# A layer norm, attention and quantized feed-forward kernel on eight cores: 24 weight pieces summed in the first stage, every normed row transposed on TensorE, the attention output transposed by DMA, groups reordered

## The chip, the cores and the metric

The kernel runs on the eight cores of one Trainium2 chip, all with the same program and no exchange between them. Core c takes batch c/2 and one half of its 4096 positions as queries; its keys are all 4096 positions, its own half first. The time is that of the slowest core, in device microseconds. Granted TensorE clock is a share of full speed (1.0 is 2.4 GHz, 0.5 is 1.2 GHz).

## The reference

```python
xn = layernorm(x)                                   # x: [4, 4096, 1024], fp32
q, k, v = xn @ Wq.T + bq, xn @ Wk.T + bk, xn @ Wv.T + bv
q = q * t + rotate_every_two(q) * t                 # t: a table of sines and cosines
k = k * t + rotate_every_two(k) * t
attn = softmax(q @ k.T / sqrt(512)) @ v
h = layernorm(xn) * gamma + beta
h = gelu(qlinear(h, w1, b1))                        # 1024 -> 4096
ffn = qlinear(h, w2, b2)                            # 4096 -> 1024
out = x + attn + ffn
# qlinear: each row is scaled by 127 / max|row| and rounded, the weight by
# 1 / mean|w|, rounded and clipped to -1, 0, 1; the product is divided by both
```

The weight's scale needs the mean of |w| over the whole of w1 and w2. So each of their 64 pieces (128 x 1024, 512 KB) is loaded twice: once to be summed, once to be rounded.

## The kernel before, in words

A core has 32 rows of tiles of 128 positions as keys; the first 16 are its queries as well.

**First stage.** Positions are worked in eight groups of four rows (`POS`, the order; groups of `OWN_POS` hold queries too). For each row VectorE takes statistics (`row_stats`), ScalarE writes the normed row to `big1` in bf16 (`apply`), and the row is transposed into `xnT`: rows 0 to 7 and the first two of each later group on TensorE (`xn_transposes`, a PSUM bank each of two, copied out by ScalarE in `xnT_evict`), the other two by DMA (`transpose_x`, SyncE). TensorE then makes `product(u)`, u from 0 to 95: eight matmuls of 128x512 into one of six banks, eight products a group for the keys (weight `wk`) and eight more where the group holds queries (`wq`). VectorE adds the bias and multiplies by the table (`key_evict`); keys stay in `big0`, queries go to HBM. The tables `STATS`, `NORM_AT`, `APPLY_AT` and `TRANS_AT` say behind which product each step of a row stands in its engine's program.

**Second stage, tiles 0 to 15.** The normed rows serve as values; Wv is applied to the result. TensorE's loop `i` makes, in this order: `front(i+1, 0..3)` with `out_transposes(i-1)` after the second (eight 128x128 transposes of the attention output `ob`), `second(i, 0)`, `out_product(i-1)` (16 matmuls of `obT` by `wv`), then `front(i+1, 4)`, `second(i, 1)`, `front(i+1, 5)`, `second(i, 2)` and so on to `second(i, 7)`. `front` is a score product of 8 matmuls into one of four banks (`FB`); `second` is 8 matmuls of the transposed probabilities `pt` into the two banks `OB`. VectorE evicts each score product with its maximum (`score_evict`), ScalarE takes the exponential of a tile only after the maximum of all eight (`exp`), SyncE transposes each of the eight chunks by DMA (`transpose`). ScalarE evicts the attention output (`out_evict`), VectorE copies its transposes out of PSUM into `obT`, and adds the bias to the output product (`xr`, c == 4). All engines work in program order.

**Weights.** GpSimd loads through four staging buffers: the eight pieces of Wv, which it casts itself; then the 64 pieces to be summed, 13 in each of tiles 1 to 5, even ones summed by ScalarE and odd ones by VectorE (`abs_sum`); then the 64 again, rounded by VectorE in tiles 6 to 13 in three passes (`quantize`), one in nearly every step c, and stored to HBM as fp8. A buffer is loaded again as soon as it is free.

**Third stage, tiles 16 to 31.** The feed-forward part has the same loop: `front` takes w1 and `second` w2, with scores and exponentials replaced by hidden values and GELU. w1 is loaded into the key memory as tile 15's score products free it, w2 likewise.

## Time and profile before

| | us |
|---|---|
| median of 3 runs | 1330.76 (1242.11 to 1340.33) |
| profiled execution | 1234.93 |
| its span on core 6, the slowest | 1233.2 |
| spans of the other cores | 1207.8 to 1228.4 |
| TensorE busy on core 6 | 1149.2 (93%) |
| VectorE, ScalarE, GpSimd busy | 689.4, 416.3, 307.4 |
| mean granted clock, core 6 | 0.975 |

The span runs from the first to the last instruction of a core. Busy time is what the profile records of an engine; a busy TensorE may still be at the lower clock. Each wait is put down to the engine or DMA whose event ended it.

### The profile page before, as it was taken

How to read it: one execution, taken by the hardware profiler on the slowest of the kernel's cores; microseconds unless marked ns; L12 is line 12 of the kernel's file. 1: busy time of each engine (PE TensorE's matmuls, PEld its weight loads, DVE VectorE, ACT ScalarE, POOL GpSimd, SP SyncE). 2: the span in 40 equal slices, each digit the busy share in tenths (PEclk: the TensorE clock that was granted, in tenths of full speed). 3: DMA queues.
4: the chain of work that ended last, by engine and by line, in shares of the span. 5: the costliest groups of instructions: out<-in, count | busy, mean ns of one | idle time of the engine just before them, and what ended most of it. 6: DMA issues, size and time to landing. Idle time of an engine off the chain costs nothing.

```text
span 1233.2 us, 18293 instructions; the slowest of 8 cores (1207.8 to 1233.2 us)
## 1 busy us (share of the span) xinstructions
PE 1149.2 (93%) x5410; PEld 523.8 (42%) x5410; DVE 689.4 (56%) x1386; ACT 416.3 (34%) x705; POOL 307.4 (25%) x373
## 2 busy tenths in 40 slices
PE   4799999899989989979999988799999999999998
PEld 2344444344434434434444433344444444444443
DVE  3567664244434457667777633356655565666662
ACT  2224230234444222222222222344444445544441
POOL 3300001312212112222323241133322332233310
PEclk9989999999999999989999998999999999999999
DMA  9949624969999978999899696934444454455543
GB/s 291 324 124 258 190 83 115 236 140 259 253 233 258 244 162 218 201 193 228 224 214 211 173 222 133 229 96 124 116 116 133 112 150 128 120 123 118 116 118 96
DMA packets 222865, 218.33 MB, mean 177 GB/s; under 512 B 176544, under 2 KB 176544, under 8 KB 222768
## 3 DMA queue, kind: packets, MB, share of 16 engines
q1 hardware_dynamic: 188016, 94.42, 35.9%
q0 software_dynamic: 34464, 121.69, 35.6%
q10 hardware_dynamic: 288, 1.05, 0.3%
q8 instruction: 45, 0.74, 0.3%
q14 instruction: 52, 0.43, 0.1%
HBM read 146.84 MB, written 29.36 MB: 143 GB/s over the span
## 4 chain that ended last, share of the span: by engine, by line
PE 68%; DMA 14%; DVE 6%; issue 5%; ACT 3%; SPq 2%; DVEq 0%; POOL 0%; ACTq 0%; POOLq 0%
PE pb L580 26%; PE pb L573 25%; PE pb L531 13%; DMA stg<-w_c 6%; PE pb L619 2%; DMA w1q_sp<-stg 2%; SPq L383 2%; ACT pr L1020 2%; DMA tin<-stg 1%; DMA w2q_sp<-stg 1%; DVE fb L792 1%; DVE stg L879 1%; DVE stg L874 1%; DMA pt<-pr 1%; DMA stg<-x_keys 1%
## 5 line engine op out<-in xcount | busy, mean ns | idle before, releaser
L580 PE MATMUL pb<-big,pt 128*128 128x512 bf16 (+1 forms) x2048 | 472.3, 382 | 16.7 <-DMA pt<-pr 14.9
L573 PE MATMUL pb<-big,tin 128*128 128x512 bf16 (+1 forms) x2048 | 478.7, 384 | 1.6 <-DMA tin<-stg 1.6
L580 PEld LDWEIGHTS pb<-big,pt 128*128 128x128 bf16 x2048 | 200.8, 98 | 263.2 <-issue 25.1
L573 PEld LDWEIGHTS pb<-big,tin 128*128 128x128 bf16 x2048 | 202.4, 99 | 247.0 <-issue 15.2
L1020 ACT ACTIVATE pr<-fb,st 128x512 bf16<-128x512 f32 x128 | 90.5, 708 | 258.3 <-DVE st L800 248.6
L814 DVE SCALAR_TENSOR_TENSOR fb<-pb,st,big 128x512 f32<-128x512 f32 x128 | 95.7, 749 | 122.6 <-PE pb L573 119.7
L792 DVE TENSOR_SCALAR_CACHE_REDUCE fb<-pb 128x512 f32<-128x512 f32 x128 | 87.7, 686 | 109.8 <-PE pb L573 98.7
L439 POOL DMA_DIRECT2D stg<-w_c x128 | 68.5, 536 | 308.1 <-DVE stg L879 135.5
L1044 ACT ACTIVATE fb<-fb 128x512 f32<-128x512 f32 x128 | 80.2, 628 | 175.6 <-DVE fb L814 174.1
L531 PE MATMUL pb<-xnT,wk 128*128 128x512 bf16 x512 | 115.9, 387 | 2.5 <-ACT xnT L984 2.5
L1039 ACT ACTIVATE pr<-fb,st 128x512 f16<-128x512 f32 x128 | 92.0, 800 | 28.3 <-DVE st L836 28.3
L823 DVE TENSOR_REDUCE mx<-fb 128x1 f32<-128x512 f32 x128 | 86.8, 678 | 18.9 <-ACT fb L1044 17.4
L477 POOL TENSOR_TENSOR stg<-stg 128x1024 f32<-128x1024 f32 x16 | 37.6, 2351 | 174.3 <-ACT stg L1058 172.4
L531 PEld LDWEIGHTS pb<-xnT,wk 128*128 128x128 bf16 x512 | 50.5, 99 | 64.3 <-issue 7.9
L682 DVE SCALAR_TENSOR_TENSOR big<-pb,bk,tab 128x512 bf16<-128x512 f32 x64 | 47.7, 745 | 53.2 <-PE pb L531 53.2
L1052 ACT ACTIVATE stg<-stg 128x1024 bf16<-128x1024 f32 x32 | 33.8, 1055 | 100.9 <-DMA stg<-w_c 100.6
L619 PE MATMUL pb<-wv,obT 128*128 128x512 bf16 x256 | 59.5, 387 | 8.4 <-DVE obT L923 8.4
L842 DVE TENSOR_SCALAR pr<-pr 128x512 bf16<-128x512 f16 x128 | 37.4, 304 | 47.8 <-ACT pr L1039 47.7
L884 DVE TENSOR_SCALAR stg<-stg 128x1024 fp8e4<-128x1024 bf16 x64 | 44.4, 694 | 34.5 <-DMA w1q_sp<-stg 15.8
L869 DVE TENSOR_REDUCE wsum<-stg 128x1 f32<-128x1024 f32 x32 | 38.9, 1217 | 43.3 <-DMA stg<-w_c 43.3
L531 PE MATMUL pb<-xnT,big 128*128 128x512 bf16 x256 | 56.9, 379 | 0.0
L879 DVE TENSOR_SCALAR stg<-stg 128x1024 bf16<-128x1024 f32 x64 | 44.4, 694 | 12.2 <-DVE stg L874 12.1
(84 smaller groups left out, 702.1 us busy)
## 6 DMA issues: line engine op xcount, KB each, us to landing
stg<-w_c POOLq DMA_DIRECT2D x128, 512.0 KB, 6.5
x<-x_keys SPq DMA_DIRECT2D x30, 512.0 KB, 6.2
tab<-rope_c SPq DMA_DIRECT2D x32, 256.0 KB, 4.1
partial<-xr SPq DMA_DIRECT2D x16, 512.0 KB, 5.8
stg<-x_keys POOLq DMA_DIRECT2D x16, 512.0 KB, 5.9
xr<-partial POOLq DMA_DIRECT2D x16, 512.0 KB, 4.0
big<-x_keys POOLq DMA_DIRECT2D x16, 512.0 KB, 5.1
out<-xr SPq DMA_DIRECT2D x15, 512.0 KB, 2.8
```

The lines of the kernel that those rows point to most:

```text
L439: e.dma_start(out=wst[u % 4], in_=src).then_inc(p_ws[u % 4], 16)
L531: mm = e.matmul(PB[u % 6][:], w[:, pi * 1024 + dj * 128:pi * 1024 + (dj + 1) * 128], xnT[p % 2][:, dj * 512:(dj + 1) * 512], start=(dj == ...
L573: mm = e.matmul(FB[k % 4][:], tin[t % 2][:, j * 128:(j + 1) * 128], (big0[:, c * 4096 + j * 512:c * 4096 + (j + 1) * 512] if t < 16 else w ...
L580: return e.matmul(OB[h][:], pt[:, c * 512 + s * 128:c * 512 + (s + 1) * 128], (big1[:, c * 4096 + s * 1024 + h * 512:c * 4096 + s * 1024 + ...
L619: mm = e.matmul(VB[h][:], obT[:, j * 128:(j + 1) * 128], wv[:, j * 1024 + h * 512:j * 1024 + (h + 1) * 512], start=(j == 0), stop=(j == 7))
L792: e.tensor_scalar(out=fb[:, c * 512:(c + 1) * 512], in0=FB[k % 4][:], scalar1=1.0, scalar2=-3.0e38, op0=ALU.mult, op1=ALU.max, accum_out=m ...
L814: e.scalar_tensor_tensor(out=fb[:, c * 512:(c + 1) * 512], in0=FB[k % 4][:], scalar=stc(RQ + t - 16), in1=b1s[c], op0=ALU.mult, op1=ALU.ad ...
L823: e.reduce_max(mx8[:, c:c + 1], fb[:, c * 512:(c + 1) * 512], axis=AX.X, apply_absolute_value=True).then_inc(p_hm, 1)
L879: e.tensor_scalar(out=wob, in0=wst[u % 4], scalar1=-MAGIC32, scalar2=-1.0, op0=ALU.add, op1=ALU.max).then_inc(p_q2, 1)
L1020: e.activation(out=pr[:, c * 512:(c + 1) * 512], in_=fb[:, c * 512:(c + 1) * 512], func=AF.Exp, scale=SCORE_SCALE, bias=stc(EB + t % 2), a ...
L1039: e.activation(out=prh[:, c * 512:(c + 1) * 512], in_=fb[:, c * 512:(c + 1) * 512], func=AF.Identity, scale=stc(SX2 + t % 2), bias=stc(MAG ...
L1044: e.activation(out=fb[:, c * 512:(c + 1) * 512], in_=fb[:, c * 512:(c + 1) * 512], func=AF.Gelu).then_inc(p_ge, 1)
```

## The change

It moves work between engines and in time; the arithmetic is the same.

- **Rows 4k+2 and 4k+3** of groups 2 to 7 are transposed on TensorE as well (24 DMA transposes less, 96 transposes more), and `TRANS_AT` gets 12 more entries.
- **The order of the first stage**: the first three products are made in halves of 256 positions; query products 0 to 3 of group 0, key products 0 to 3 of group 1, query products 4 to 7 and key products 4 to 7 follow each other. Rows 4 to 7 are loaded behind two query weights instead of eight. Four of the rope tables are loaded by GpSimd.
- **24 pieces summed early** (`EARLY`): ScalarE loads and sums them in the first stage, ten in a spare buffer, 14 in that buffer and four row buffers. Of the other 40, four are summed in tile 0 and nine in each of tiles 1 to 4.
- **Gates**: Wv's loads wait for tile 0's last chunk transpose; each tile's pieces wait until the tile's attention output is transposed (`p_obt`). In a tile VectorE sums after score evictions 4 to 7, and rounds two pieces after eviction 4, one after 5, one after 6 and four after 7. Rounding takes tiles 5 to 12. w1's first four loads wait for `p_obt` of tile 14's loop.
- **The attention output** is transposed by two DMA transposes on SyncE behind the tile's eight chunks. `out_transposes` and VectorE's copy are gone; `out_product` stands one `front` and one `second` later.
- **Third stage**: odd tiles from 17 on accumulate in `VB` instead of `OB`.

```diff
-TRANS_AT = {15: (4, 5, 6, 7), 26: (8,), 28: (9,), 34: (12,), 37: (13,), 48: (16,), 51: (17,), 58: (20,), 61: (21,),
+TRANS_AT = {9: (4, 5), 11: (6, 7), 28: (8,), 29: (9,), 30: (10,), 31: (11,), 36: (12,), 37: (13,), 38: (14,), 39: (15,),
...
+EARLY = 24
+EARLY_LOAD = [28 + 4 * m for m in range(10)] + [69 + (3 * m) // 2 for m in range(14)]
+EARLY_SUM = [31 + 4 * m for m in range(10)] + [74 + (3 * m) // 2 for m in range(14)]
+ABS_TILE = (4, 9, 9, 9, 9)
+ABS_SLOT = {4: 1, 5: 1, 6: 1, 7: 2}
+QUANT_TILES = range(5, 13)
+QUANT_SLOT = {4: 2, 5: 1, 6: 1, 7: 4}
...
@@ SyncE, tile i
                     for c in range(8):
                         transpose(i, c)
+                    if 1 <= i <= 16:
+                        t = i - 1
+                        e.wait_ge(p_oa, 2 * t + 2)
+                        if t:
+                            e.wait_ge(p_wvm, 2 * t)
+                        for h in range(2):
+                            e.dma_start_transpose(
+                                out=obT[:, h * 512:(h + 1) * 512].rearrange("p (s q) -> p s q", s=4),
+                                in_=ob[:, h * 512:(h + 1) * 512]).then_inc(p_obt, 16)
@@ GpSimd
+                e.wait_ge(p_tr[7], 16)
+                for m in range(4):
+                    load_piece(m)
+                for m in range(8):
+                    e.wait_ge(p_ws[m % 4], 16 * (m // 4 + 1))
+                    e.tensor_copy(wv[:, m * 1024:(m + 1) * 1024], wst[m % 4]).then_inc(p_wvc, 1)
+                    load_piece(m + 4)
+                for i in range(1, 5):
+                    e.wait_ge(p_obt, 32 * i)
+                    for k in range(abs_first(i), abs_first(i + 1)):
+                        load_piece(abs_load(k))
+                for i in QUANT_TILES:
+                    e.wait_ge(p_obt, 32 * i)
+                    k0 = 8 * (i - 5)
+                    for k in range(k0, k0 + 4):
+                        load_piece(quant_load(k))
+                    for k in range(k0, k0 + 8):
+                        if k + 4 < k0 + 8:
+                            load_piece(quant_load(k + 4))
+                        spill_piece(k)
...
+                e.wait_ge(p_obt, 32 * 14)
                 for c in range(4):
                     load_w1(c)
@@ TensorE, first stage
+                xn_transposes(0)
+                xn_transposes(1)
+                e.wait_ge(a_xnT, 2)
+                product(0, slice(0, 256))
+                product(1, slice(0, 256))
+                xn_transposes(2)
+                xn_transposes(3)
+                product(2, slice(0, 256))
...
@@ TensorE, tile i
-                    front(i + 1, 0)
-                    front(i + 1, 1)
-                    if 1 <= i <= 16:
-                        out_transposes(i - 1)
...
-                        if c == 0 and 1 <= i <= 16:
+                        if c == 1 and 1 <= i <= 16:
                             out_product(i - 1)
```

Three places show what moves. In the listings `fb,mx<-pb` is a score eviction, `wsum<-stg` the sum of a piece, `st<-mx` and `st<-st` behind it the row's maximum and the exponentials' bias.

VectorE in the loop of tile 0, where the scores of tile 1 are evicted. Before:

```order
L792 TENSOR_SCALAR fb,mx<-pb 128x512 [waits p_front_bank_done,p_probs_made,p_score_max_made]
L792 TENSOR_SCALAR fb,mx<-pb 128x512 [waits p_front_bank_done,p_probs_made] x5
L861 TENSOR_REDUCE st<-lp 128x1 [waits p_probs_made]
L863 RECIPROCAL st<-st 128x1 [waits p_l_step]
L792 TENSOR_SCALAR fb,mx<-pb 128x512 [waits p_front_bank_done,p_probs_made]
L935 TENSOR_TENSOR bb<-bb,xr 128x1024 [waits p_bias_loaded]
L792 TENSOR_SCALAR fb,mx<-pb 128x512 [waits p_front_bank_done,p_probs_made]
L798 TENSOR_REDUCE st<-mx 128x1 [waits p_front_bank_evicted]
L800 TENSOR_SCALAR st<-st 128x1 [waits p_score_max_made]
```

After:

```order
L863 TENSOR_SCALAR fb,mx<-pb 128x512 [waits p_front_bank_done,p_probs_made,p_score_max_made]
L863 TENSOR_SCALAR fb,mx<-pb 128x512 [waits p_front_bank_done,p_probs_made] x4
L941 TENSOR_REDUCE wsum<-stg 128x1 [waits p_stage_loaded1]
L863 TENSOR_SCALAR fb,mx<-pb 128x512 [waits p_front_bank_done,p_probs_made]
L933 TENSOR_REDUCE st<-lp 128x1 [waits p_probs_made]
L935 RECIPROCAL st<-st 128x1 [waits p_l_step]
L941 TENSOR_REDUCE wsum<-stg 128x1 [waits p_stage_loaded3]
L863 TENSOR_SCALAR fb,mx<-pb 128x512 [waits p_front_bank_done,p_probs_made]
L1001 TENSOR_TENSOR bb<-bb,xr 128x1024 [waits p_bias_loaded]
L863 TENSOR_SCALAR fb,mx<-pb 128x512 [waits p_front_bank_done,p_probs_made]
L869 TENSOR_REDUCE st<-mx 128x1 [waits p_front_bank_evicted]
```

Two sums, each waiting for a staged piece, stand after the fifth and the sixth eviction, where none stood.

VectorE in a rounding tile; a piece is rounded by three `stg<-stg` rows. Before, a part of the loop from the fourth eviction on:

```order
L792 TENSOR_SCALAR fb,mx<-pb 128x512 [waits p_front_bank_done,p_probs_made]
L874 TENSOR_SCALAR stg<-stg,st 128x1024 [waits p_stage_loaded2]
L879 TENSOR_SCALAR stg<-stg 128x1024 [waits p_w_rounded,p_w_quantized]
L884 TENSOR_SCALAR stg<-stg 128x1024 [waits p_w_clipped,p_w_spilled0]
L910 TENSOR_TENSOR xr<-pb,bb 128x512 [waits p_rows_stored1,p_wv_bank_done]
L910 TENSOR_TENSOR xr<-pb,bb 128x512 [waits p_wv_bank_done]
L792 TENSOR_SCALAR fb,mx<-pb 128x512 [waits p_front_bank_done,p_probs_made]
L874 TENSOR_SCALAR stg<-stg,st 128x1024 [waits p_stage_loaded3]
L879 TENSOR_SCALAR stg<-stg 128x1024 [waits p_w_rounded,p_w_quantized]
L884 TENSOR_SCALAR stg<-stg 128x1024 [waits p_w_clipped,p_w_spilled1]
L792 TENSOR_SCALAR fb,mx<-pb 128x512 [waits p_front_bank_done,p_probs_made]
L861 TENSOR_REDUCE st<-lp 128x1 [waits p_probs_made]
```

After, from the sixth eviction on:

```order
L863 TENSOR_SCALAR fb,mx<-pb 128x512 [waits p_front_bank_done,p_probs_made]
L933 TENSOR_REDUCE st<-lp 128x1 [waits p_probs_made]
L935 RECIPROCAL st<-st 128x1 [waits p_l_step]
L946 TENSOR_SCALAR stg<-stg,st 128x1024 [waits p_stage_loaded2]
L951 TENSOR_SCALAR stg<-stg 128x1024 [waits p_w_rounded,p_w_quantized]
L956 TENSOR_SCALAR stg<-stg 128x1024 [waits p_w_clipped,p_w_spilled0]
L863 TENSOR_SCALAR fb,mx<-pb 128x512 [waits p_front_bank_done,p_probs_made]
L946 TENSOR_SCALAR stg<-stg,st 128x1024 [waits p_stage_loaded3]
L951 TENSOR_SCALAR stg<-stg 128x1024 [waits p_w_rounded,p_w_quantized]
L956 TENSOR_SCALAR stg<-stg 128x1024 [waits p_w_clipped,p_w_spilled1]
L863 TENSOR_SCALAR fb,mx<-pb 128x512 [waits p_front_bank_done,p_probs_made]
L869 TENSOR_REDUCE st<-mx 128x1 [waits p_front_bank_evicted]
```

The pieces were spread one to an eviction; now two stand ahead of the sixth eviction (not shown), one behind it, one behind the seventh, and four behind the maximum.

TensorE in a tile of the second stage. Before, from the second score product on:

```order
L573 MATMUL pb<-big,tin 128x512 [waits p_front_bank_evicted]
L573 MATMUL pb<-big,tin 128x512 x7
L608 MATMUL pb<-identb,ob 128x128 [waits p_attention_out_evicted,p_wv_bank_evicted]
L608 MATMUL pb<-identb,ob 128x128 x7
L573 MATMUL pb<-big,tin 128x512 [waits p_front_bank_evicted]
L573 MATMUL pb<-big,tin 128x512 x7
L573 MATMUL pb<-big,tin 128x512 [waits p_front_bank_evicted]
L573 MATMUL pb<-big,tin 128x512 x7
L580 MATMUL pb<-big,pt 128x512 [waits p_chunk_transposed0,p_attention_out_evicted]
L580 MATMUL pb<-big,pt 128x512 x7
L619 MATMUL pb<-wv,obT 128x512 [waits p_attention_outT_evicted]
L619 MATMUL pb<-wv,obT 128x512 x15
```

After, from the first second product on:

```order
L659 MATMUL pb<-big,pt 128x512 [waits p_chunk_transposed0,p_attention_out_evicted]
L659 MATMUL pb<-big,pt 128x512 x7
L652 MATMUL pb<-big,tin 128x512 [waits p_front_bank_evicted]
L652 MATMUL pb<-big,tin 128x512 x7
L659 MATMUL pb<-big,pt 128x512 [waits p_chunk_transposed1]
L659 MATMUL pb<-big,pt 128x512 x7
L692 MATMUL pb<-wv,obT 128x512 [waits p_attention_out_transposed,p_wv_bank_evicted]
L692 MATMUL pb<-wv,obT 128x512 x15
```

The transposes of `ob` are gone, and the product of `obT` stands behind one more score product and one more second product; it waits for the DMA's semaphore instead of VectorE's copy.

## Rows read from the trace of the kernel before

**Rows 1.** The cores: span and mean granted TensorE clock.
```profile
core 6: 1233.2 us, clock 0.975
```

**Rows 2.** Busy us by window: PE, PEld, DVE, ACT, POOL, clock, DMA, GB/s.
```profile
700.00:750.00 50.00, 42.41 (x182) 17.79 (x180) 12.99 (x35) 15.35 (x36) 16.28 (x24) 0.88 1.03 198
...
900.00:950.00 50.00, 50.00 (x233) 22.70 (x232) 31.96 (x67) 25.28 (x35) 17.31 (x12) 1.00 0.47 122
```

**Rows 3.** TensorE's waits: line, releaser, us in total, times, longest.
```profile
PE pb L608 <- ACT ob L1033: 25.9, 9, 7.9
...
PE pb L545 <- ACT big L975: 19.6, 3, 15.3
...
PE pb L580 <- DMA pt<-pr: 14.9, 6, 4.3
```

**Rows 4.** Chain of waits, first stage: start us, us, what.
```profile
86.16 0.45 PE pb L545 x8
...
101.32 5.18 PE pb L531 x24
```

**Rows 5.** Timeline of tile 1: start, us, engine, line, operation, count, [idle before].
```profile
254.59 0.72 ACT L1020 ACTIVATE pr<-fb,st 128x512 bf16<-128x512 f32 x1 [21.64 <-DVE st L800]
...
255.54 11.66 SPq L383 DMA_TRANSPOSE pt<-pr  x8
...
268.85 3.62 PE L619 MATMUL pb<-wv,obT 128*128 128x512 bf16 x16
```

**Rows 6.** TensorE's timeline where the first stage stands still.
```profile
61.68 1.93 PE L545 MATMUL pb<-identb,big 128*128 128x128 bf16 x16 [4.58 <-ACT xnT L984]
...
64.85 16.13 PE L531 MATMUL pb<-xnT,wk 128*128 128x512 bf16 x64 [1.25 <-ACT xnT L984]
```

**Rows 7.** GpSimd's timeline: casts of the third and sixth query weight.
```profile
32.90 1.04 POOL L429 CAST big<-big 128x1024 bf16<-128x1024 f32 x1 [0.27 <-DMA big<-wq_c]
...
38.96 1.04 POOL L429 CAST big<-big 128x1024 bf16<-128x1024 f32 x1 [1.63 <-DMA big<-wq_c]
```

**Rows 8.** The page's groups: busy us, mean ns of one, idle before.
```profile
L792 DVE TENSOR_SCALAR_CACHE_REDUCE fb<-pb 128x512 f32<-128x512 f32 x128 | 87.7, 686 | 109.8 <-PE pb L573 98.7
...
L1052 ACT ACTIVATE stg<-stg 128x1024 bf16<-128x1024 f32 x32 | 33.8, 1055 | 100.9 <-DMA stg<-w_c 100.6
```

**Rows 9.** Timeline, start of the second stage: TensorE, then GpSimd.
```profile
210.50 20.88 PE L573 MATMUL pb<-big,tin 128*128 128x512 bf16 x96
...
211.27 2.15 POOL L439 DMA_DIRECT2D stg<-wv_c  x4 [26.78 <-PE pb L531]
...
215.38 1.04 POOL L451 CAST wv<-stg 128x1024 bf16<-128x1024 f32 x1 [0.91 <-DMA stg<-wv_c]
...
227.73 0.53 POOL L439 DMA_DIRECT2D stg<-w_c  x1 [0.56 <-POOL wv L451]
```

**Rows 10.** SyncE's transposes pt<-pr, landing, from 1000 us and in tile 14.
```profile
DMA to landing us min/median/max: 2.4/2.4/2.5
...
DMA to landing us min/median/max: 2.4/18.8/24.7
```

**Rows 11.** TensorE's timeline: output transposes in tiles 6 and 14.
```profile
438.28 1.01 PE L608 MATMUL pb<-identb,ob 128*128 128x128 bf16 x8 [5.69 <-ACT ob L1033]
...
709.68 0.61 PE L608 MATMUL pb<-identb,ob 128*128 128x128 bf16 x8
```

**Rows 12.** VectorE's timeline: additions of an output row; one piece rounded.
```profile
274.05 1.28 DVE L910 TENSOR_TENSOR xr<-pb,bb 128x512 f32<-128x512 f32 x2
...
700.86 0.75 DVE L874 TENSOR_SCALAR stg<-stg,st 128x1024 f32<-128x1024 f32 x1
...
702.65 0.69 DVE L884 TENSOR_SCALAR stg<-stg 128x1024 fp8e4<-128x1024 bf16 x1 [0.17 <-DVE stg L879]
```

**Rows 13.** Chain of waits near 734 us: start us, us, what.
```profile
733.69 17.72 DMA tin<-stg
```

**Rows 14.** TensorE's timeline, tile 16.
```profile
803.22 5.24 PE L619 MATMUL pb<-wv,obT 128*128 128x512 bf16 x16 [8.45 <-DVE obT L923]
```

More of the change, by code:

```diff
@@ L90, in applied @@
 def applied(n):
-    return n + 1 if n < 2 else n - 1
+    return n + 1 if n < 3 else n
 def build_nc():
@@ L192, in build_nc @@
         FB, OB, VB = pb[0:4], pb[4:6], pb[6:8]
+        early = [x[0], x[1], x[2], x[3], pad]
         prh = pr.bitcast(F16)
@@ L284, in build_nc, with slot_range, abs_first, abs_of @@
         p_cx = sem("p_ffn_row_centred")
-        def abs_chunks(i, c):
-            if not 1 <= i <= 5:
+        def slot_range(first, slots, count, c):
+            a = min(sum(slots.get(j, 0) for j in range(c)), count)
+            b = min(sum(slots.get(j, 0) for j in range(c + 1)), count)
+            return range(first + a, first + b)
+        def abs_first(i):
+            return EARLY + sum(ABS_TILE[:i])
+        def abs_of(i, own_parity):
+            if not 0 <= i < 5:
                 return []
-            k0 = 13 * (i - 1) + sum(ABS_STEP[:c])
-            return [k for k in range(k0, k0 + ABS_STEP[c]) if k < 64]
-        def quant_step(i):
-            return QUANT_STEP.get(i, (1,) * 8) if 6 <= i <= 13 else (0,) * 8
+            return [k for k in range(abs_first(i), abs_first(i + 1)) if k % 2 == own_parity]
+        def dve_abs(i, c):
+            ks = abs_of(i, 1)
+            return [ks[m] for m in slot_range(0, ABS_SLOT, len(ks), c)]
         def quant_chunks(i, c):
-            k0 = sum(sum(quant_step(j)) for j in range(6, i)) + sum(quant_step(i)[:c])
-            return range(k0, k0 + quant_step(i)[c])
+            return slot_range(8 * (i - 5), QUANT_SLOT, 8, c) if i in QUANT_TILES else ()
+        def abs_load(k):
+            return 8 + k - EARLY
+        def quant_load(k):
+            return 48 + k
         with nc.Block("layer") as blk:
@@ new lines, in _ @@
+                for pi in range(4):
+                    cast_wq(pi)
+                second_tab(0)
+                second_tab(1)
+                for pi in range(4, 8):
+                    cast_wq(pi)
+                for b in range(2):
+                    second_tab(2 + b)
+                    spill_q(0, b)
+                for b in range(2, 4):
+                    spill_q(0, b)
+                for o in range(1, 4):
+                    for b in range(4):
+                        spill_q(o, b)
@@ L443, in _ @@
                 e.wait_ge(a_mm, 96)
-                for u in range(4):
-                    stage(u)
                 e.dma_start(out=bb[:], in_=d["bv_bc"]).then_inc(p_bb, 16)
@@ L517, in _, with product @@
             def _(e):
-                def product(u):
-                    p, s = UNITS[u]
-                    pi, own = s % 8, s >= 8
+                def product(u, part=slice(0, 512)):
+                    p, own, pi = UNITS[u]
                     if u >= 6:
@@ L665, in key_evict @@
                 def key_evict(u):
[L666 to L667 removed]
+                    p, own, pi = UNITS[u]
                     if u == 0:
@@ L990, in _, with early_slot, early_turn, early_load @@
                 e.activation(out=stc(WARM + 1), in_=stc(WARM), func=AF.Sqrt)
+                def early_slot(k):
+                    return 4 if k < 10 else (k - 10) % 5
+                def early_turn(k):
+                    return sum(early_slot(j) == early_slot(k) for j in range(k + 1))
+                def early_load(k):
+                    if early_turn(k) > 1:
+                        e.wait_ge(p_abA, max(j for j in range(k) if early_slot(j) == early_slot(k)) + 1)
+                    elif k >= 10:
+                        e.wait_ge(a_xn, applied(27))
+                    e.dma_start(out=early[early_slot(k)][:], in_=wsrc(k)).then_inc(a_es[early_slot(k)], 16)
+                def early_sum(k):
+                    piece = early[early_slot(k)]
+                    e.wait_ge(a_es[early_slot(k)], 16 * early_turn(k))
+                    e.activation(out=piece[:], in_=piece[:], func=AF.Abs, accum_out=wsum[:, k:k + 1]).then_inc(p_abA, 1)
                 norm_sqrt(0)
@@ L1006, in _ @@
                         apply(n, batch_of(n))
-                    for n in TRANS_AT.get(u, ()):
-                        xnT_evict(n)
+                    if u > 11:
+                        for n in TRANS_AT.get(u, ()):
+                            xnT_evict(n)
+                    for k in range(EARLY):
+                        if EARLY_SUM[k] == u:
+                            early_sum(k)
+                    for k in range(EARLY):
+                        if EARLY_LOAD[k] == u:
+                            early_load(k)
                     if u == 82:
```

294 lines of the change are left out of this document (143 added, 151 removed).

## The prediction

> **What bounds the kernel now.** I read the cores first: all times below are of core 6, the slowest [rows 1]. Then the windows: from 900 us on TensorE is busy without a gap, while the fifty microseconds from 700 hold 42.4 us of it at a granted clock of 0.88 and a DMA share of 1.03 [rows 2]. Then the list of waits: TensorE lost 25.9 us on ScalarE's eviction of the attention output, 19.6 us on normed rows in the first stage and 14.9 us on transposed probabilities [rows 3]; 8.45 us more once, on the copy of the transposed output [rows 14]. TensorE at its 2.4 GHz level does 24 matmuls in 5.18 us, so a product of eight takes 1.73 us, and eight 128x128 transposes take 0.45 us [rows 4]. A steady tile of the second stage is 64 + 64 + 16 matmuls, 31.1 us, and 0.45 us more with the transposes that go. So the kernel is TensorE's, and what can be won are its stalls.
>
> I call T(i) the end of the last score product of tile i. After T(i) come four second products of tile i-1 (6.9 us) and four score products of tile i+1 (6.9 us). The exponentials of tile i start 1.6 us after T(i): in tile 1 at 254.59, with T(1) at about 253.0, which is the output product's 268.85 less 9 products and 0.45 us [rows 5]. SyncE takes 11.7 us for the eight transposes behind them in that tile [rows 5].
>
> **First stage.** Before, product 16 starts at 64.85, with 4.58 us the last of its waits, and 64 matmuls then take 16.13 us instead of 13.9, since the clock had fallen to 1.2 GHz in the gap [rows 6]; so the sixteen products and eight rows count as done at about 67.1. After, rows 4 to 7 are loaded behind two query weights instead of eight, and their statistics stand at products 7 to 9. I let x4 to x7 land about where the third to sixth query weight landed, 33 to 39 us [rows 7], which gives a wait of 3.7 us for row 4, 1.6 us for row 7 and twelve products done at 50.9; four more make 57.8, with some slow matmuls 58.5. Gain 8.6 us. Half-width products at the start give about 3 us of that. Against it: twelve more rows on TensorE at 0.45 us, 5.4 us; and ahead of products 32, 40 and 88 the group's last row is transposed at the last moment, so ScalarE's copy of about 1.2 us is open, 3.6 us. The early sums cost ScalarE 24 x 1.24 us (1.055 and an accumulator read) [rows 8], about 30 us; from product 72 to 93 I count 37 us of work in 38 us, which costs about 0.7 us. The net is +1 us, bounded by -5 (no waits for rows 4 to 7) and +6 (ScalarE held up by loads of 6 to 10 us).
>
> TensorE's 0.45 us for eight blocks is 56 ns each [rows 4]. The Trainium skill, "TensorE: Matmul & The Clock Gate", Part 4: PE-mode transpose, gives about 275 ns for one in a kernel; by that the 96 added here would cost 26 us and the 128 removed in the second stage would return 35 us. The trace does not agree, and the sum goes by 56 ns.
>
> **The first two tiles of the second stage.** Here I see the largest loss. Before, the weight pieces load from 211.3 [rows 9], beside tile 0's transposes. After, GpSimd waits for tile 0's last transpose. With T(0) at 224.5 (eight products from 210.5 [rows 9]), the exponentials at 225.9 (the table load is done earlier) and a transpose every 1.41 us that is 239.2. From the first load to the first cast are 4.1 us, and GpSimd then paces 2.13 us a piece; the tenth load is issued 16.5 us after the first [rows 9]. So the piece that VectorE sums after its fifth eviction of tile 1 lands at 259.9. VectorE arrives there at 235.6 (T(0), four score products, a second product, a score product, an eviction) and works in order: evictions 6 to 8 of tile 1, the row maximum and the exponentials are behind it, and behind the second sum (piece 27, 264). The exponentials of tile 1 start at 268.7 instead of 246.7. TensorE has four score banks and stops at 253.8. The first output product needs the transposed output: 16 us after the exponentials, 284.8. Before it started at 268.85 [rows 5]; with 3.45 us of work that now stands ahead of it and a slow clock after a gap of 7 us (about 1.9), the loss is 14 us. It is +10 if the pieces land faster, +17 if slower.
>
> The 16 us: 0.95 from exponential to the first issue, nine further issues at 1.41 (11.3 for eight in a quiet tile), 2.4 from issue to landing when the DMA engines are quiet, as from 1000 us on [rows 5, 10]. The output product stands 19 us after T(i), the transposed output comes at 1.6 + 16 = 17.6. So the wait of 25.9 us [rows 3] isn't removed but moved; its slack was 1.7 us before (10.35 against 8.6) and is 1.5 now.
>
> A page speaks against this edit: the Trainium skill, "VectorE: DVE Perf Modes", The three transpose paths, has 1309 ns for a 128x128 block by DMA against 390 on TensorE. By that the eight blocks would take 10.5 us in place of 3.8, and each tile would be 6.7 us longer. The trace disagrees: four blocks are issued every 1.19 us and land in 2.4 us [rows 10].
>
> **Tiles 1 to 4, nine pieces each.** Loads start when the output is transposed (g). Four buffers, 4.1 us to the first and 1.6 us more for each: ScalarE's last sum ends at g + 16.3 to 17.3, and the next exponentials may start at g + 13.6 without loss. That is 2.7 to 3.7 us late against 1.5 of slack, some 1.9 us a tile with the clock. Before, these four tiles took 137.8 us (284.4 to 422.2, from the starts of the output product and of the transposes [rows 5, 11]); after 4 x 33 = 132. Gain 6 us; 0 if loads are slow.
>
> **Rounding, eight tiles.** One piece costs VectorE three passes, 700.86 to 703.34, 2.48 us [rows 12]. After g: 4.2 to the first piece, two pieces 5.0, two additions 1.28, an eviction 0.69 and the softmax sum 0.36, a piece 2.5, an eviction, a piece, an eviction, the maximum 0.4 [rows 8, 12]: 18.4 us with the start of the exponentials. With 16.5 from exponentials to g the loop is 34.9 us, 34.0 at the least, and it is VectorE, the loads and SyncE in one ring; TensorE's 31.1 us hide in it. Before, the eight tiles from 6 on took 34.6 us each (432.6 to 709.7 between the output transposes, net of the wait of 5.69) [rows 11]. So a tile is worth nothing: T(6) to T(15) took 308.8, and after I get 7 x 34.9 plus two quieter ones plus what VectorE waits in tile 14 for the first affine row (its GpSimd work now behind eight DMA issues and g), 313. Cost +4.
>
> **Tiles 15 and 16 and the end.** Before, w1 was loaded into tile 14's transposes (median landing 18.8 us [rows 10]); the feed-forward row's transpose landed 17.7 us late and TensorE's first product of tile 16 started at 751.6 instead of 737.8 (709.68 and 21.2 us of work to T(15), four second products) [rows 11, 13], with 1.8 us slow behind it: 15.5 us. After, w1 starts at g of tile 14 and ends 9 us into tile 15, so about 9 are still lost: gain 6, at best 15. In tile 16 TensorE waited 8.45 us at 803.22 because VectorE's copy stood behind a GELU [rows 14]. That copy is gone, but the output's transposes now stand behind eight chunk transposes that took 18 us with w2 loading: landed near 805. Gain 1, bounds 8 and -4. The last product no longer waits for its bank: 1.8 us gained.
>
> **Sum.** +1 + 14 - 6 + 4 - 6 - 1 - 1.8 = +4 us. Against the profiled execution, 1234.93 us (span 1233.2), that is 1239, a ratio of 1.003. On the median of 1330.76 it is 1335 us.
>
> **Rivals.** *The quiet DMA wins:* gates keep bulk loads out of the transposes, so no stall is left in tiles 1 to 16 but the first: w1 -15, tile 16 -8, rounding at 34.0 (-7), first stage -5, tiles 1 to 4 -8. With +12 of tile 0 that is -25 to -35 us, ratio 0.975, 1298 us. For it: landing of 2.4 us in quiet tiles against 18.8. Against: the ring above has 3.4 us too much without any contention. Chance 0.19.
>
> *The output's transpose is late:* from tile 5 to 12 each microsecond of landing above 2.4 goes into the ring eight times. Pieces rounded behind the row maximum load while the next transposes run. If landings are 5.5 to 7 us in tiles 1 to 16, that is +3 to +4.6 a tile, +40 to +60 in all, ratio 1.04, 1384 us; above 3 us a tile it is slower by over 2%. For it: SyncE took 26.6 us for eight in tile 14's traffic, two more would take 6. Against: most pieces land before. Chance 0.25. The Trainium skill, "DMA: Bandwidth & Descriptors", Queues, rings and completion order, says that each DMA engine takes packets from its rings in turn, which is how loads would stretch these transposes.
>
> *It doesn't act:* VectorE's early sums don't hold the scores, since pieces land by 245; then the +14 is gone, 1220, ratio 0.988. Chance 0.05, within 2% too. The forecast itself has 0.51.
>
> **Range.** The forecast's own terms reach from -20 to +30 us: ratio 0.984 to 1.024. With half of each outer rival, 0.975 to 1.03, 1298 to 1370 on the median. The three runs shown lie from 1242.11 to 1340.33, so a median of three may come from the lower end as well: 1242.11 x 0.983 = 1220. I give 1220 to 1370. Two per cent is about what a measurement of this kernel can tell from no change. Faster by over 2%: 0.18; within: 0.54; slower: 0.28.
>
> **What would show it.** DVE idle ahead of a piece's sum near 236 to 260 and a TensorE gap near 254 and 277; output products waiting for a DMA in most tiles from 2 to 12; rounding tiles of 34 to 36 us; the first stage ending near 211; less idle near 735 to 750. I am wrong if the rounding tiles come out at 31 to 32 us, which would need VectorE's first piece ahead of g, or if the landings of the output's transposes exceed 5 us.

## The result, and the profile after

| | before | after |
|---|---|---|
| median of 4 runs each, us | 1286.43 | 1280.68 |
| profiled execution, us | 1234.93 | 1274.97 |
| span of the slowest core, us | 1233.2 (core 6) | 1273.4 (core 2) |
| ratio | | 1.0349, 95% interval 1.0206 to 1.0493 |

The change makes the kernel 3.5% slower. The two medians stand the other way round because both sets mix in executions in which one die ran at a lower clock; the ratio leaves those out.

The cores of after, the answer to [rows 1] (span, mean granted TensorE clock):

```profile
core 2: 1273.4 us, clock 0.969
...
core 6: 1255.5 us, clock 0.975
```

Every core is slower than the slowest of before, so the loss isn't one core's. Now TensorE's waits on core 2, beside [rows 3]:

```profile
PE pb L692 <- DMA obT<-ob: 33.9, 13, 8.2
PE pb L652 <- DVE fb L863: 22.0, 8, 11.0
PE pb L659 <- ACT ob L1133: 21.6, 8, 5.3
PE pb L615 <- ACT big L1040: 19.4, 4, 14.2
PE pb L601 <- ACT xnT L1049: 9.3, 7, 2.3
PE pb L652 <- DMA tin<-stg: 6.6, 1, 6.6
```

The wait of 25.9 us on the output's eviction has become three: for the transposed output, for VectorE's score evictions, and again for ScalarE's eviction of `ob`, now ahead of the second products. The next view is the output's transposes by tile name, all 32 of them in the second stage:

```profile
L419 SPq DMA_TRANSPOSE obT<-ob x32: 1188/1260/2657, 290.1 to 845.4; - x32
...
DMA to landing us min/median/max: 2.4/2.5/4.2
```

So the transposes themselves are quick. TensorE waits 33.9 us for them, but they land 2.5 us after their issue at the median and 4.2 at most; what is late is the moment at which they can be issued. The releaser named in the list of waits is only the last link.

The timeline of tile 0's loop, VectorE, then TensorE, then ScalarE (compare [rows 5], where tile 1's exponentials start at 254.59 and the output product at 268.85):

```profile
271.41 1.22 DVE L941 TENSOR_REDUCE wsum<-stg 128x1 f32<-128x1024 f32 x1 [27.12 <-DMA stg<-w_c]
```

```profile
273.38 6.64 PE L652 MATMUL pb<-big,tin 128*128 128x512 bf16 x24 [10.99 <-DVE fb L863]
285.27 3.57 PE L659 MATMUL pb<-big,pt 128*128 128x512 bf16 x8 [5.25 <-ACT ob L1133]
...
294.16 3.61 PE L692 MATMUL pb<-wv,obT 128*128 128x512 bf16 x16 [1.39 <-DMA obT<-ob]
```

```profile
278.23 0.72 ACT L1120 ACTIVATE pr<-fb,st 128x512 bf16<-128x512 f32 x1 [4.05 <-DVE st L871]
```

VectorE stands 27 us in front of a sum whose piece hasn't come, with three score evictions behind it; TensorE runs out of score banks and stops for 11 us. This part came as predicted.

A tile of sums, tile 3: GpSimd's loads, ScalarE's sums and the exponentials behind them, SyncE, TensorE, and the end of the row maximum on VectorE.

```profile
373.36 2.08 POOL L504 DMA_DIRECT2D stg<-w_c  x4 [23.58 <-DMA obT<-ob]
...
388.18 0.53 POOL L504 DMA_DIRECT2D stg<-w_c  x1 [0.88 <-ACT stg L1151]
...
412.29 2.08 POOL L504 DMA_DIRECT2D stg<-w_c  x4 [23.58 <-DMA obT<-ob]
```

```profile
378.66 1.06 ACT L1151 ACTIVATE stg<-stg 128x1024 bf16<-128x1024 f32 x1 [14.37 <-DMA stg<-w_c]
...
392.46 1.06 ACT L1151 ACTIVATE stg<-stg 128x1024 bf16<-128x1024 f32 x1 [4.83 <-DMA stg<-w_c]
394.99 1.06 ACT L1151 ACTIVATE stg<-stg 128x1024 bf16<-128x1024 f32 x1 [1.38 <-DMA stg<-w_c]
396.04 0.71 ACT L1120 ACTIVATE pr<-fb,st 128x512 bf16<-128x512 f32 x1
```

```profile
396.97 10.55 SPq L402 DMA_TRANSPOSE pt<-pr  x8
407.67 2.50 SPq L419 DMA_TRANSPOSE obT<-ob  x2
```

```profile
403.06 3.19 PE L659 MATMUL pb<-big,pt 128*128 128x512 bf16 x8 [4.00 <-ACT ob L1133]
```

```profile
391.30 0.15 DVE L871 TENSOR_SCALAR st<-st 128x1 f32<-128x1 f32 x1
```

Here is the whole ring. At 373.36 the output is transposed and four loads start; the ninth load is issued at 388.18, when ScalarE has freed its buffer, and its piece is summed by ScalarE at 394.99; the exponentials stand behind that sum on ScalarE and start at 396.04 without any idle time; 16.25 us later the output is transposed (412.29). The ring is 22.7 + 16.25 = 38.9 us, against TensorE's 31.1. The row maximum and the bias had been ready since 391.45, so the exponentials wait for their own engine's sum. TensorE's row is a wait the prediction didn't have: exponentials that late also push ScalarE's eviction of `ob` past the moment when `second(i, 0)` wants the banks.

A rounding tile, tile 12 (loads, VectorE's first piece, the exponentials, and the next tile's load):

```profile
702.79 1.59 POOL L504 DMA_DIRECT2D stg<-w_c  x3 [5.90 <-DMA obT<-ob]
...
738.50 0.54 POOL L539 DMA_DIRECT2D stg<-x_keys  x1 [5.17 <-DMA obT<-ob]
```

```profile
708.63 0.76 DVE L946 TENSOR_SCALAR stg<-stg,st 128x1024 f32<-128x1024 f32 x1 [9.30 <-DMA stg<-w_c]
```

```profile
722.51 0.72 ACT L1120 ACTIVATE pr<-fb,st 128x512 bf16<-128x512 f32 x1 [30.02 <-DVE st L871]
```

19.7 us from loads to exponentials, 16.0 from there to the transposed output: 35.7. And the third stage's entry, the answer to [rows 13, 14]:

```profile
794.98 8.68 PE L652 MATMUL pb<-big,tin 128*128 128x512 fp8e4 x32 [6.57 <-DMA tin<-stg]
...
848.12 5.96 PE L692 MATMUL pb<-wv,obT 128*128 128x512 bf16 x16 [8.15 <-DMA obT<-ob]
```

**Where the 40.2 us came in.** I use the starts of the output product, one in each tile, on both traces. In after that product stands 3.45 us later in TensorE's order, which is taken off once and given back at the end.

| stretch | before | after | difference | predicted |
|---|---|---|---|---|
| start to first score product of tile 0 | 210.50 | 219.06 | +8.6 | +1 |
| from there to the first output product, less 3.45 | 58.35 | 71.65 | +13.3 | +14 |
| first to fifth output product (sums) | 137.7 | 154.2 | +16.5 | -6 |
| fifth to fourteenth (rounding and one more) | 308.8 | 320.9 | +12.1 | +4 |
| to the fifteenth (tile 15) | 47.2 | 39.4 | -7.8 | -6 |
| to the sixteenth (tile 16) | 40.7 | 39.4 | -1.3 | -1 |
| to the end, with 3.45 given back | 430.0 | 428.7 | -1.2 | -1.8 |

These are the slowest core of each trace. From the mean of the eight cores to the mean of the eight, the first four differences are +4.7, +15.0, +17.8 and +15.9: the choice of core makes the first row look larger and the rounding smaller than they are.

### The profile page after: what moved, and what is told of

Its sections match the earlier page's. It is cut to its first block, busy times and chain, and to the rows that moved or that the text cites. A ratio compares the mean times of both kernels' runs of the same rounds, so it can differ in the third digit from the quotient of the medians.

```text
span 1273.4 us, 18294 instructions; the slowest of 8 cores (1255.5 to 1273.4 us)
## 1 busy us (share of the span) xinstructions
PE 1157.2 (91%) x5402; PEld 524.8 (41%) x5402; DVE 665.3 (52%) x1357; ACT 440.9 (35%) x743; POOL 292.6 (23%) x353
## 4 chain that ended last, share of the span: by engine, by line
PE 49%; DMA 17%; SPq 12%; issue 7%; DVE 7%; ACT 4%; POOL 2%; DVEq 0%; ACTq 0%; POOLq 0%
PE pb L659 19%; PE pb L652 19%; SPq L402 10%; PE pb L601 10%; DMA stg<-w_c 9%; DMA obT<-ob 3%; DVE bst L761 2%; SPq L419 1%; DVE stg L946 1%; ACT pr L1120 1%; DMA pad<-w_c 1%; DVE stg L951 1%; DVE fb L863 1%; DMA w1q_sp<-stg 1%; PE pb L692 1%
## 5 line engine op out<-in xcount | busy, mean ns | idle before, releaser
L652 PE MATMUL pb<-big,tin 128*128 128x512 bf16 (+1 forms) x2048 | 472.5, 382 | 28.6 <-DVE fb L863 22.0
L659 PE MATMUL pb<-big,pt 128*128 128x512 bf16 (+1 forms) x2048 | 473.8, 383 | 21.6 <-ACT ob L1133 21.6
L601 PE MATMUL pb<-xnT,wk 128*128 128x512 bf16 (+1 forms) x536 | 119.3, 382 | 9.3 <-ACT xnT L1049 9.3
L504 POOL DMA_DIRECT2D stg<-w_c x104 | 56.1, 542 | 288.6 <-DMA obT<-ob 159.3
L692 PE MATMUL pb<-wv,obT 128*128 128x512 bf16 x256 | 67.6, 425 | 33.9 <-DMA obT<-ob 33.9
L946 DVE TENSOR_SCALAR stg<-stg,st 128x1024 f32<-128x1024 f32 x64 | 48.2, 753 | 70.9 <-DMA stg<-w_c 70.9
L601 PEld LDWEIGHTS pb<-xnT,wk 128*128 128x128 bf16 x536 | 53.3, 101 | 68.5 <-issue 15.3
L941 DVE TENSOR_REDUCE wsum<-stg 128x1 f32<-128x1024 f32 x20 | 24.4, 1220 | 90.1 <-DMA stg<-w_c 90.1
L1151 ACT ACTIVATE stg<-stg 128x1024 bf16<-128x1024 f32 x20 | 21.1, 1057 | 137.5 <-DMA stg<-w_c 137.5
L692 PEld LDWEIGHTS pb<-wv,obT 128*128 128x128 bf16 x256 | 26.6, 107 | 74.5 <-issue 53.2
```

The lines of the kernel that those rows point to most:

```text
L601: mm = e.matmul(PB[u % 6][:, part], w[:, pi * 1024 + dj * 128:pi * 1024 + (dj + 1) * 128], xnT_v(p)[:, dj, part], start=(dj == 0), stop=(d ...
L652: mm = e.matmul(FB[k % 4][:], tin[t % 2][:, j * 128:(j + 1) * 128], (big0[:, c * 4096 + j * 512:c * 4096 + (j + 1) * 512] if t < 16 else w ...
L659: return e.matmul((VB if t >= 17 and t % 2 else OB)[h][:], pt[:, c * 512 + s * 128:c * 512 + (s + 1) * 128], (big1[:, c * 4096 + s * 1024 ...
L692: mm = e.matmul(VB[h][:], obT[:, j * 128:(j + 1) * 128], wv[:, j * 1024 + h * 512:j * 1024 + (h + 1) * 512], start=(j == 0), stop=(j == 7))
L946: e.tensor_scalar(out=wst[u % 4], in0=wst[u % 4], scalar1=stc(SW + (k >= 32)), scalar2=MAGIC32, op0=ALU.mult, op1=ALU.add).then_inc(p_q1, 1)
```

## Experiments

Ratios are to the kernel before, which ran beside each group on the same chip, three rounds each, with a 95% interval behind them.

**The gates, taken away.** Theory: landing beside loads; rival: the ring of gate and loads.

```diff
 # GpSimd, after, tiles 1 to 12
-                    e.wait_ge(p_obt, 32 * i)
```

> The changed kernel, but GpSimd's loads of the pieces of tiles 1 to 12 no longer wait until the tile's attention output is transposed; the order of all engines stays. The ring theory (the wait puts the piece's landing, the sums or roundings, the next exponentials, ten transposes and the next gate one behind another) expects the sum tiles to fall from 38.5 to 33-35 us and the rounding tiles from 36.3 to 32-34 us, in all 35 to 50 us less than the changed kernel, a ratio to the kernel before of 0.99 to 1.01. The rival, contention (the attention output's transposes land late once loads run beside them, each microsecond late goes into the tile), expects no gain or a loss: ratio 1.03 to 1.06, with TensorE waiting 5 us or more for the transposed output in most tiles.

Ratio 1.0562, 1.0463 to 1.0661. TensorE's first wait, and the landings of the output's transposes:

```profile
PE pb L690 <- DMA obT<-ob: 81.8, 13, 9.6
```

```profile
DMA to landing us min/median/max: 2.4/5.5/13.5
```

The ring theory missed and its rival came in: opening the ring costs more than it gives. Landings go from 2.5 to 5.5 us, and the output product is late in 13 tiles. Whether the ring was the limit in after can't be read from this run, since contention took its place. The Trainium skill, "DMA: Bandwidth & Descriptors", Queues, rings and completion order, says that a DMA engine serves its rings in turn; by that rule loads stretch a transpose that is issued among them, and the trace agrees, with 2.5 us behind the gates and 5.5 without.

**One part of the change alone.** Before, with the attention output by DMA behind the chunks, no gates.

```diff
 # SyncE, before, tile i, behind its eight chunks
+                        for h in range(2):
+                            e.dma_start_transpose(out=obT[...], in_=ob[...]).then_inc(p_otr, 16)
 # TensorE and VectorE: out_transposes and the copy removed; out_product at c == 1, additions at c == 5
```

> The kernel before with one part of the change alone: the attention output transposed by two DMA transposes behind the tile's eight chunks, the output product one score and one second product later; loads, sums and roundings as before, without gates. The ring theory expects the same time as before within 1%: TensorE's 25.9 us of waiting for the evicted output turn into about as much for the transposed one. Contention expects +2 to +4 us in each of tiles 1 to 14, ratio 1.02 to 1.04. That the part is a gain by itself (128 TensorE transposes and a wait less) would be 0.97 to 0.98.

Ratio 1.0613, 1.0523 to 1.0703.

```profile
PE pb L620 <- DMA obT<-ob: 88.1, 11, 17.9
```

```profile
DMA to landing us min/median/max: 2.5/8.6/13.4
```

This one edit costs more than the whole change (1.035, on another set of runs). The gates and the rest around it give 2.6 points back.

**The same, with the product 7 us later.** `out_product` at c == 3, the additions at c == 7.

> The kernel of before with the attention output by DMA, and its product two score and two second products later (7 us more for the transposes to land), VectorE's additions behind it. If the cost is latency against one fixed place in TensorE's program: waits for the output fall from 88 to under 20 us and the ratio from 1.061 to 1.00 to 1.02. If it is throughput (the two transposes and what stands behind them on SyncE are late because loads take the DMA engines): the next tile's chunks are late instead, ratio 1.04 to 1.06.

Ratio 1.0257, 1.0223 to 1.0292; core 4, TensorE's first wait:

```profile
PE pb L620 <- DMA obT<-ob: 66.3, 7, 22.2
```

Both theories hold in part. Seven tiles of fifteen now run at 31.1 to 33.2 us from product to product, so there it was latency against a fixed place. But three tiles of sums take 38.4 to 48.3, one of rounding 41.5 and the one in which w1 loads 53.7, and the longest wait is 22.2 us: seven microseconds of slack don't cover that. The median landing is 7.4 us, where it was 8.6 before the move.

**The gate moved forward**, to the tile's last chunk transpose.

```diff
-                    e.wait_ge(p_obt, 32 * i)
+                    e.wait_ge(p_tr[7], 16 * (i + 1))
```

> The changed kernel with the same gates moved to the tile's last chunk transpose, some 3 us ahead of the attention output's. The ring theory expects nearly each of these microseconds back in each of tiles 1 to 12: 25 to 40 us less than the changed kernel, ratio 1.00 to 1.015. Contention expects the two output transposes to be hit by the four loads: landing 5 us instead of 2.4, and at most 15 us of gain.

Ratio 1.0320, 1.0231 to 1.0410: not to be told from after. Over the first twelve tiles a tile takes 36.0 us instead of 37.0, but now the loads meet the output's two transposes: their median landing stays 2.5, the longest is 10.7, and TensorE's wait for them rises from 33.9 to 52.3 us. The ring theory had wanted nearly all of the 3 us a tile back and a ratio of 1.00 to 1.015; it got 1 us, so here too contention takes what the ring gives.

**The product later, in after.** c == 3 and c == 7 as above.

> After, with the output product two score and two second products later (7 us more for its transposes) and VectorE's additions behind eviction 7. Theory (a tile's 36 to 38 us are a ring from exponentials to transposed output to loads to sums or rounding and back, which the product's place doesn't touch): TensorE's wait only moves, from the transposed output to ScalarE's eviction and the scores, ratio within 0.01 of after's 1.035. Rival (the wait of 33.9 us on the transposed output is the loss): 20 us and more come back, ratio 1.01 to 1.02.

Ratio 1.0265, 1.0190 to 1.0341. TensorE's waits, core 0:

```profile
PE pb L659 <- ACT ob L1133: 36.5, 11, 6.2
PE pb L652 <- DVE fb L863: 22.3, 8, 10.0
```

No wait for `obT` is left, and 33.9 us of it gave back 0.8 points, which the two intervals don't separate from nothing. The time went into the eviction of `ob`. So it is the ring that sets a tile, and which of its links TensorE meets depends only on its program's order.

**Tile 0 without sums**; the four pieces go to tiles 1 to 4, loaded straight behind Wv.

```diff
-ABS_TILE = (4, 9, 9, 9, 9)
+ABS_TILE = (0, 10, 10, 10, 10)
```

> The changed kernel without the four sums in tile 0 (ten pieces in each of tiles 1 to 4 instead); the four pieces are still loaded early. If VectorE standing at the sum after its fifth eviction makes the loss of the first two tiles, the first output product starts 18 to 24 us earlier than in the changed kernel (294 us there), less about 4 us given back by the longer sum tiles: 14 to 20 us off the whole, ratio to the kernel before 1.02. If instead Wv's late loads set the first output product, the gain is under 8 us.

Ratio 1.0319, 1.0227 to 1.0410. The stop at tile 1's exponentials is gone (they start at 254.59 as in before, in place of 278.23), and yet:

```profile
255.54 21.60 SPq L402 DMA_TRANSPOSE pt<-pr  x8
```

```profile
287.75 4.51 PE L692 MATMUL pb<-wv,obT 128*128 128x512 bf16 x11 [15.73 <-DMA obT<-ob]
```

The eight transposes, 10.8 us in after, now run beside Wv's loads and take 21.6. Of 24 us won at the exponentials 6.4 are left at the output product. The ratio isn't to be told from after's 1.035, and it is the rival that came in: taking away the sums leaves the first output product late, because Wv loads late and beside the transposes.

**Wv at once, in after.** This is the term of +14 by itself.

```diff
 # GpSimd, at the start of the second stage
-                e.wait_ge(p_tr[7], 16)
```

> After, with Wv and the four pieces of tile 0 loaded as soon as the first stage ends. The prediction put +14 us on that gate. Theory: the sums of tile 0 find their pieces, the first output product starts near 276 instead of 294, ratio 0.012 to 0.016 below after, 1.02. Rival: the loads stretch tile 0's transposes, and the gain is under 5 us, ratio 1.03.

Ratio 1.0191, 1.0082 to 1.0300, which is 0.016 below after, some 19 us, though the intervals overlap. On the slowest core the first output product starts at 282.95 instead of 294.16; in the mean of the eight cores it is 275.8 instead of 291.9, and the theory had 276.

**The output back on TensorE**, all else of the change but the gates on pieces kept: sums ten to a tile in tiles 1 to 4, rounding one to an eviction.

```diff
 # after
-                    e.wait_ge(p_obt, 32 * i)
-                            e.dma_start_transpose(
-                                out=obT[:, h * 512:(h + 1) * 512].rearrange("p (s q) -> p s q", s=4),
-                                in_=ob[:, h * 512:(h + 1) * 512]).then_inc(p_obt, 16)
+                        if c == 1 and 1 <= i <= 16:
+                            out_transposes(i - 1)        # TensorE, as in before
-ABS_TILE = (4, 9, 9, 9, 9)
+ABS_STEP = (1, 1, 1, 1, 1, 1, 2, 2)
-                e.wait_ge(p_obt, 32 * 14)
+                e.wait_ge(p_tr[7], 16 * 15)              # w1
```

> After, but the attention output is transposed on TensorE and copied by VectorE as before, so no piece waits for it: the 40 later sums are spread ten to a tile over tiles 1 to 4, rounding one piece to a score eviction over tiles 5 to 12; the first stage of after with its early sums stays, and w1 waits for tile 14's chunks. Theory (the late attention output is the change's cost): sum tiles at 33 us or less, rounding tiles at 33 to 35, no loss in tiles 1 to 4, ratio to before 0.97 to 1.00, at least 0.03 below after. Rival (first stage and tile 0 are the cost, the tiles behind only show it): ratio 1.01 to 1.03.

Ratio 0.9933, 0.9903 to 0.9963. Four points come back, and the tiles show how: from one output product to the next it is 32.2, 32.5, 31.7, 31.5, then once 39.6, then 32.0 and six times 31.5 to 31.9, and 38.5 and 38.9 in the last two, at the turn to the third stage. Of the early tiles one stands out, the first, with 45.3:

```profile
274.65 6.16 PE L681 MATMUL pb<-wv,obT 128*128 128x512 bf16 x16 [5.39 <-POOL wv L509]
...
311.38 1.01 PE L670 MATMUL pb<-identb,ob 128*128 128x128 bf16 x8 [8.13 <-ACT ob L1131]
```

This kernel differs from after in three things at once: who transposes the output, the gates on the pieces, and the places of sums and rounding in a tile. That the transposes by DMA are the expensive one rests on the kernel with that part alone (1.0613); what the places are worth wasn't run by itself.

**And Wv at once** (the same wait removed as above):

> The output on TensorE as in the first of these kernels, and Wv's loads no longer wait for tile 0's last chunk. In the gated one the second output product starts 45.3 us after the first, 13.8 more than a tile's 31.5: Wv lands late (a wait of 5.39 us), the sum pieces behind it hold VectorE's evictions, and tile 2's exponentials come late (a wait of 8.13 us). Theory (the gate on Wv is that loss): the first output product starts near 270 and the second 32 to 36 us later, ratio to before 0.980 to 0.985. Rival (Wv's and the pieces' loads now stretch tile 0's and tile 1's transposes as they did in before): the second product comes no earlier than 315, ratio 0.990 to 0.995.

Ratio 0.9818, 0.9670 to 0.9966. Its core 0, the slowest:

```profile
core 0: 1200.5 us, clock 0.988
```

```profile
271.93 3.62 PE L680 MATMUL pb<-wv,obT 128*128 128x512 bf16 x16
...
303.45 3.62 PE L680 MATMUL pb<-wv,obT 128*128 128x512 bf16 x16
```

31.5 us in place of 45.3. In the first stretch of [rows 2] (the same columns) TensorE is busy throughout at full clock, and w1's arrival stops nothing:

```profile
700.00:750.00 50.00, 49.87 (x238) 22.68 (x236) 21.65 (x46) 16.60 (x30) 20.39 (x25) 1.00 0.85 216
```

Why w1 stops nothing here isn't shown: rounding ends in the same tile in the kernel with Wv gated, and there this tile takes 38.5 us; over the cores of this one it takes 31.5 to 38.1. Over the first four tiles the means of the eight cores are 137.9 us with the gate on Wv and 127.6 without.

This version beats both kernels: 1202.05 us profiled against 1234.93 and 1274.97, though these are of different chips; the ratio is the measure, and its interval is wide, as it rests on two executions.

**The same without the early sums**, 13 pieces in each of tiles 1 to 5, rounding in tiles 6 to 13.

> The kernel above without the early sums: 13 pieces summed in each of tiles 1 to 5 and rounding in tiles 6 to 13 as in before; the rest, the first stage's order and its transposes on TensorE among it, stays. If the early sums are what lengthens the first stage: it ends at 210 to 213 as in before, not 217, and if they are worth little behind it the ratio is 0.985 to 0.99. If the first stage's extra 4.6 us are the order and the transposes: it still ends near 217, sum tiles of 13 pieces take 34 us, ratio 0.99 to 1.00.

Ratio 0.9947, 0.9893 to 1.0001. The first score product starts at 214.9 to 217.7 over the cores, mean 216.1; with the early sums it was 217.0, and before 212.6. So the early sums cost the first stage 1 us at most (in the kernels above that have them the mean is 216.2 to 217.3); the rest of its loss, some 3.5 us, lies in what this kernel keeps, the new order and the twelve rows more on TensorE, which weren't told apart. What the early sums give back behind is about 1.3 points by the two ratios, but the intervals overlap; the trace shows four tiles of 36.9 to 40.4 us among the first nine, where the other has one above 36.

**Rows 4k+2 and 4k+3 by DMA again**, on the kernel with Wv gated.

> The kernel above, and rows 4k+2 and 4k+3 of groups 2 to 7 transposed by DMA again in the first stage. Theory (these rows cost TensorE 5.4 us of work and the stalls on ScalarE's copy some 4 us): the second stage begins 5 to 10 us earlier than in the kernel above, ratio 0.005 to 0.008 lower. Rival (their DMA transposes meet the early pieces' loads, as the attention output met loads): rows land 5 us and more later and the second stage begins no earlier, ratio the same or up to 0.01 higher.

No ratio came of it; its lowest of five runs is 1227.37 us, 22 above the other's lowest. TensorE, core 6:

```profile
PE pb L604 <- DMA xnT<-big: 19.7, 2, 9.9
```

The rows' landings are 8.8 us at the median and 17.8 at most, and the first score product starts at 217.9 to 240.3 over the cores, not 214 to 219. The one core that wasn't held up, core 4 (217.9), had a span of 1193.4. So with pieces loading in the first stage these rows do belong on TensorE.

**w1's gate alone**, in before.

```diff
 # GpSimd, ahead of w1's first loads
+                e.wait_ge(p_tr[7], 16 * 15)
```

> Before with one more wait: GpSimd loads w1's first chunks only when tile 14's last chunk is transposed. Theory (w1's loads stretch tile 14's transposes, and that is what tile 15 lost): TensorE reaches tile 16 5 to 10 us earlier, the landings of tile 14's transposes fall from 18.8 us to under 8, ratio 0.992 to 0.996. Rival (the loads are what is late, whenever they start): TensorE waits for w1 in place of the row, ratio 1.00 to 1.01.

Ratio 0.9978, 0.9949 to 1.0006: inconclusive as a time. In the trace tile 15 takes 42.3 us from product to product in place of 47.2, which is the right size and sign (-5), and the landings of tile 14's transposes fall from 18.8 to 6.8 us, as the theory had it; but 0.4% is what the interval can't separate.

## Why the prediction was wrong

The forecast was 1.003 with a range of 0.975 to 1.03, and the ratio came out at 1.035, near the 1.04 of the rival of a late output transpose. That rival's mechanism is not what happened in this kernel: it needed landings of 5.5 to 7 us, and they were 2.5. It is what happens when the gates are taken away. What failed was the forecast's own sum. The median of after, 1280.68 us, does lie in the 1220 to 1370 us that the prediction gives, but that is luck of a wide range: the prediction had 1335 for it, and the median of before fell from 1330.76 to 1286.43 with one more run.

- **What bounds the kernel**: right. With its stalls gone a tile takes 31.5 us, 31.1 of products and the transposes, as read from [rows 4], and nine of fifteen tiles of the best version are within 1.2 us of it.
- **First stage, +1: wrong, +8.6.** Half of it is the choice of core. I compared with core 6 of before, which starts the second stage at 210.50 when the eight cores lie from 209.9 to 215.1; mean to mean (212.6 to 217.3) it is +4.7, inside my bounds of -5 to +6. I had the early sums as the danger, and they cost 1 us at most.
- **First two tiles, +14: right**, 13.3 in the trace, and 0.012 and 0.016 of the ratio (14 and 19 us, with intervals that overlap) where the gate on Wv was removed, without and with the output by DMA. VectorE held in order by a piece came as written, but the loss isn't made by it alone: without the sums the first output product gained only 6.4 us, and the late loads of Wv kept the rest.
- **Tiles 1 to 4, -6: this is the step that failed, +16.5.** I let the first piece land 4.1 us after its issue and the next every 1.6 us, so that ScalarE's last sum would end 16.3 to 17.3 us behind the transposed output. It ended 22.7 behind it in tile 3. The 4.1 us came from [rows 9], the first four loads of Wv; here the first landed in 5.3, the sum of the last of nine began 21.6 us after the first issue, 2 us a piece rather than 1.6, and the ninth load alone took 6.8 us from issue to sum. A buffer is loaded again only when its sum is done, on either engine, and VectorE's sums wait for score evictions: that chain has VectorE, ScalarE and landing in series, and I had priced it as a pipeline. I wrote "0 if loads are slow"; the bound was wrong, because above a slack of 1.5 us every further microsecond counts in full, at the score banks, at `ob` or at `obT`.
- **Rounding, +4: half right, +12.1.** The ring was read rightly and lies at 36.2 us a tile on average (448.39 to 738.18 over eight) where I had 34.9. The first piece takes 5.8 us, not 4.2, and there it is again eight times. From exponentials to transposed output I had 16.5; it is 16.0 to 16.25.
- **Tiles 15, 16 and the end, -8.8: near**, -10.3. The wait at 848.12 is the old one of [rows 14] with another name: 8.45 us for VectorE's copy became 8.15 for a DMA behind eight chunk transposes.
- **Transposes on TensorE or by DMA.** TensorE's cost what [rows 4] say: eight stand in every tile of the best version, and its quiet tiles take 31.5 us. The Trainium skill, "TensorE: Matmul & The Clock Gate", Part 4: PE-mode transpose, with its 275 ns each would make that 33.3; the trace does not agree. On the edit as a whole I set aside the other page, the Trainium skill, "VectorE: DVE Perf Modes", The three transpose paths, for the rate of the blocks by DMA, and the trace still says 1.25 us for four. But its preference for TensorE is what the chip bears out: the transposes by DMA alone made the kernel before 6.1% slower, and 4.2 points lie between after and the first kernel with the output back on TensorE, in which the gates and the places of the pieces changed too.
- **One rival's sum.** With the +14 gone, 1239 less 14 is 1225 us and a ratio of 0.992; the prediction has 1220 and 0.988.
- **Quiet values.** The ring itself was written into the prediction as an argument against the quiet DMA; 3.4 us too long without contention. Every term of it was taken at its quiet value, and the bounds (34.0, 34.9) reached only downward. A ring has no slack to hide an optimistic term in.

## What to carry to other kernels

A gate that keeps bulk loads away from small transfers also puts their latency in series with the tile; it pays only if gate, loads, the work on them and the way back to the gate together are shorter than the bounding engine's tile, and that sum must be made with landings as they are when four loads start at once. Moving eight 128x128 transposes off TensorE saved 0.45 us of 31.5 and put a whole tile's timing on a DMA; the cheap-looking relief was the expensive edit. And a wait's named releaser says where TensorE stood, not what was slow: two kernels here moved that wait by 18 and by 34 us and the ratio by less than 0.01.

## What was not expected of the hardware

- The same eight transposes took SyncE 10.8 us in a quiet tile and 21.6 beside Wv's loads of 512 KB each. The output's transposes land in 2.5 us at the median behind the gates and, beside piece loads, in 5.5 to 8.6 at the median and 19.8 at most.
- The start of the second stage differs by 5 us between cores that run the same program (209.9 to 215.1 before, 214.2 to 219.3 after), which is as much as most terms of this prediction.
